# Two attention layers on 8 cores: opening matmuls padded to 128 rows, one input load, layer 1's softmax in one part

**Profiler page.** One profiled execution on the slowest core, in us unless ns is written; L12 is line 12 of the kernel. 1 busy time (PEld: TensorE's weight loads), 2 busy tenths in 40 slices (PEclk: granted clock), 3 DMA queues, 4 the chain that ended last, 5 costly groups with the idle time before them and its releaser, 6 DMA issues.

```text
span 62.2 us, 1335 instructions; the slowest of 8 cores (56.8 to 62.2 us)
## 1 busy us (share of the span) xinstructions
PE 57.8 (93%) x485; PEld 48.6 (78%) x485; DVE 37.2 (60%) x110; ACT 31.0 (50%) x70; POOL 10.1 (16%) x20
## 2 busy tenths in 40 slices
PE   0999999999999999999999999999999999999920
PEld 0657557879788988998998788988899898988700
DVE  1571562527365873399940849989989696106830
ACT  0624503530332480494743983647486597959300
POOL 4970688793000000000000000000000000000000
PEclk9999999999999999999999999999999999999999
DMA  0594000000000000000000000000000000000121
GB/s 0 121 172 98 0 0 0 0 0 0 0 0 0 11 0 0 0 0 0 0 5 11 0 0 0 5 0 0 0 0 11 0 0 0 0 0 11 21 42 21
DMA packets 1746, 0.82 MB, mean 13 GB/s; under 512 B 1187, under 2 KB 1612, under 8 KB 1740
## 3 DMA queue, kind: packets, MB, share of 16 engines
q1 hardware_dynamic: 1536, 0.64, 5.8%
q10 hardware_dynamic: 204, 0.10, 0.6%
HBM read 0.61 MB, written 0.13 MB: 12 GB/s over the span
## 4 chain that ended last, share of the span: by engine, by line
PE 93%; DVE 1%; issue 1%; DVEq 0%
PE o_ps L511 27%; PE ring_a L462 17%; PE ring_b L485 14%; PE o_ps L412 10%; PE ring_b L442 6%; PE ring_a L433 6%; PE ring_b L472 5%; PE ring_a L535 2%; PE ring_a L524 2%; PE ring_a L528 1%; PE ring_a L415 1%; PE ring_b L424 1%; PE ring_b L426 1%; DVE zeros L542 0%; DVE out_sb L679 0%
## 5 line engine op out<-in xcount | busy, mean ns | idle before, releaser
L591 DVE TENSOR_REDUCE mx_part<-ring_a 128x2 f32<-128x512 f32 x32 | 20.9, 687 | 6.7 <-PE ring_a L462 6.5
L359 ACT ACTIVATE probs<-ring_b 128x512 f32<-128x512 f32 x32 | 17.2, 597 | 3.8 <-PE ring_b L485 3.3
L511 PE MATMUL o_ps<-probs,vh 128*64 128x128 f32 x128 | 9.2, 296 | 0.0
L462 PE MATMUL ring_a<-x_st,g_st 98*128 98x256 f32 x32 | 8.6, 385 | 0.0
L511 PEld LDWEIGHTS o_ps<-probs,vh 128*64 128x64 f32 x128 | 7.6, 148 | 0.9 <-ACT probs L359 0.2
L511 PE MATMUL o_ps<-probs,tokens 128*64 128x128 f32 x128 | 8.1, 277 | 0.0
L412 PE MATMUL o_ps<-zeros 128*128 128x256 bf16 x27 | 6.1, 400 | 1.6 <-DVE zeros L542 1.6
L511 PEld LDWEIGHTS o_ps<-probs,tokens 128*64 128x64 f32 x128 | 6.9, 137 | 0.7 <-issue 0.3
L462 PEld LDWEIGHTS ring_a<-x_st,g_st 98*128 98x128 f32 x32 | 6.5, 267 | 0.9 <-issue 0.7
L462 PE MATMUL ring_a<-k_st,q_st 96*128 96x256 f32 x32 | 6.7, 306 | 0.0
L485 PE MATMUL ring_b<-g_st,x_st 98*128 98x256 f32 x32 | 6.4, 316 | 0.0
(11 more groups left out here) (70 smaller groups left out, 54.1 us busy)
## 6 DMA issues: line engine op xcount, KB each, us to landing
x_rep<-x_rep_in SPq DMA_DIRECT2D x2, 128.0 KB, 3.9
x_stats<-x_stats_in SPq DMA_DIRECT2D x1, 129.5 KB, 2.3
out<-out_sb SPq DMA_DIRECT2D x4, 32.0 KB, 1.9
pack_c<-pack_c_in SPq DMA_DIRECT2D x1, 109.5 KB, 3.5
ident<-ident_in ACTq DMA_DIRECT2D x1, 64.0 KB, 3.4
pack_b<-pack_b_in ACTq DMA_DIRECT2D x1, 29.4 KB
members<-members_in ACTq DMA_DIRECT2D x1, 4.0 KB
```

The lines of the kernel that those rows point to most:

```text
L359: nc.scalar.activation(probs[j % NP][:, :], bank_b(s)[:, :], ACT.Exp, scale=SCALE[l])._wait_ge(b_full, in_b(s) + 1).then_inc(b_free, 1)
L462: last = nc.tensor.matmul(bank[:, t * BLOCK:(t + 1) * BLOCK], queries[:, tile(b * BLOCK_TILES + t)], keys[:, block_cols(k)], start=True, s ...
L511: last = nc.tensor.matmul(o_ps[g % NO][q * VW:(q + 1) * VW, 0:BLOCK // 2], values, probs[O_ORDER.index(s) % NP][:, q0:q0 + BLOCK // 2], st ...
L591: nc.vector.reduce_max(mx_part[l][:, block_tiles(b), k:k + 1], bank_a(s)[:, :].rearrange("p (t k) -> p t k", k=BLOCK), AX)._wait_ge(a_full ...
```

**Old kernel.**

- measured time, median of 2 runs: 64.4 us (64.34 to 64.45)
- profiled execution, its own time: 63.68 us
- span of its slowest core (core 4): 62.2 us
- spans of the cores 0 to 7: 56.9, 56.8, 58.2, 61.7, 62.2, 62.1, 61.5, 60.1 us
- granted clock by the records, cores 0 to 7: 0.934, 0.938, 0.912, 1.000, 1.000, 1.000, 1.000, 0.886
- busy on core 4: TensorE, VectorE, ScalarE, GpSimd: 57.8 (93%), 37.2 (60%), 31.0 (50%), 10.1 us (16%)
- chain that ended last, on core 4: TensorE 93%

**Computes.**

```python
def layer0(x):                      # x: 8, 32, 32, 32 (B, H, W, C)
    h = group_norm(x, groups=8, eps=1e-3) * gamma + beta
    q, k, v = h @ wq + bq, h @ wk + bk, h @ wv + bv
    attn = softmax((q @ k.T) * C ** -0.5)        # 1024 x 1024 for each image
    return h + (attn @ v) @ wp + bp

def layer1(x):                      # d = 4
    q, k, v = x @ Wf + bf, x @ Wg + bg, x @ Wh + bh
    return gamma * (softmax(q @ k.T) @ v) + x
```

**Patch.**

- The weights `w_all` and the input `h` of G and V get 128 rows, of which rows 33 to 127 of the weights are zero; G gives 128 rows, and the stacks `x_st` and `g_st` of layer 0 have 128 rows, the further ones of the query stack zero.
- The second load of x (twice 32 channels, 1,024 tokens, in two halves) is gone. ScalarE, VectorE and GpSimd make the key stack, and VectorE makes h, from the load that serves the statistics, in which each quarter of the tokens has 32 partitions.
- Layer 1 has four jobs in place of six, so two maxima steps, two M, two T and the joins are gone. Fillers stand at the change of layers (Z5, Z5 and Z4, 14 matmuls), and the opening has 8, 4 and 5 in place of 9, 6 and 9.
- The weights for the tokens come with `pack_b` and are set by ScalarE, some memsets have moved between VectorE and GpSimd, and all orders are new.

```diff
-    ((0, (0, 1, 2)), (1, (0, 1, 2)), (0, (3,)), (1, (3,)), (2, (0, 1, 2, 3)), (3, (0, 1, 2, 3))),
+    ((0, (0, 1, 2, 3)), (1, (0, 1, 2, 3)), (2, (0, 1, 2, 3)), (3, (0, 1, 2, 3))),
...
-B_COLS, B_WIDTH = columns((("qn", KROWS), ("k0", XROWS), ("v0", KROWS), ("p0", VW)))
-C_COLS, C_WIDTH = columns((("turn", 2 * TURN), ("token", TOKEN), ("gamma", 1)))
+B_COLS, B_WIDTH = columns((("qn", KROWS), ("k0", P), ("v0", KROWS), ("p0", VW), ("token", TOKEN), ("gamma", 1)))
+C_COLS, C_WIDTH = columns((("turn", 2 * TURN), ("gamma", 1)))
...
-    "Z9@0 E0@0 Z6@0 N0@0 W0@0 Z9@0 G0@0 G3@0 G1@0 V1@0 S3@0 S0@0 V0@0 S1@0 S2@0 G2@0 V2@0 S7@0 M0@0 S6@0 S5@0 X0@0 "
-    "S4@0 X1@0 X2@0 S12@0 O0@0 O1@0 M1@0 S8@0 X3@0 S9@0 S10@0 X4@0 X5@0 S11@0 X6@0 S13@0 O2@0 O3@0 S15@0 M2@0 T0@0 "
-    "S14@0 X7@0 X8@0 X9@0 O4@0 O5@0 O6@0 O7@0 O8@0 O9@0 X10@0 X11@0 Y0@0 M3@0 T1@0 O10@0 O11@0 X12@0 X13@0 T2@0 S0@1 "
-    "Y1@0 O12@0 O13@0 Y2@0 X14@0 S1@1 X15@0 S2@1 S5@1 O14@0 O15@0 M0@1 S6@1 S4@1 T3@0 X0@1 X1@1 S10@1 X2@1 S9@1 M1@1 "
-    "O0@1 O1@1 O2@1 Y3@0 S8@1 X4@1 X5@1 S3@1 S11@1 X6@1 S7@1 O4@1 O5@1 O6@1 M2@1 S12@1 M3@1 M4@1 S15@1 X3@1 X7@1 "
-    "S13@1 X8@1 S14@1 T0@1 X9@1 O3@1 O7@1 M5@1 T1@1 T2@1 X10@1 X11@1 X12@1 O8@1 O9@1 O10@1 O11@1 X13@1 X14@1 T4@1 "
-    "X15@1 T3@1 O12@1 O13@1 O14@1 O15@1 Z3@0 T5@1 "
+    "Z8@0 E0@0 Z4@0 N0@0 W0@0 Z5@0 G0@0 G2@0 G1@0 V0@0 S0@0 S1@0 S2@0 V2@0 S3@0 G3@0 V1@0 M0@0 S4@0 S6@0 S7@0 X0@0 "
+    "X1@0 S5@0 X2@0 S9@0 O0@0 O1@0 M1@0 S10@0 S11@0 X3@0 S8@0 X4@0 X5@0 S15@0 O2@0 O3@0 O4@0 O5@0 M2@0 X6@0 T0@0 "
+    "X7@0 X8@0 S14@0 S12@0 X9@0 S13@0 O6@0 O7@0 O8@0 X10@0 T1@0 M3@0 X11@0 Y0@0 O9@0 O10@0 O11@0 Y1@0 X12@0 T2@0 "
+    "X13@0 X14@0 S0@1 S4@1 X15@0 S1@1 O12@0 O13@0 O14@0 O15@0 Y2@0 T3@0 S2@1 S6@1 Z5@0 Y3@0 Z5@0 S3@1 S7@1 S13@1 "
+    "Z4@0 M0@1 S5@1 S8@1 X0@1 X1@1 S9@1 X2@1 S11@1 M1@1 O0@1 O1@1 X3@1 X4@1 X5@1 S10@1 O2@1 O3@1 O4@1 M2@1 X6@1 X7@1 "
+    "S15@1 X8@1 S14@1 S12@1 X9@1 O5@1 O6@1 O7@1 M3@1 X10@1 T0@1 X11@1 T1@1 X12@1 O8@1 O9@1 O10@1 O11@1 X13@1 X14@1 "
+    "X15@1 T2@1 O12@1 O13@1 O14@1 O15@1 Z3@0 T3@1 "
 ).split()
...
-        h = sb("h", [KROWS, N])
-        x_st = sb("x_st", [XROWS, N], F32R)
-        g_st = sb("g_st", [XROWS, N], F32R)
+        key_scale = sb("key_scale", [P, 1])
+
+        w_all = sb("w_all", [P, P + VH])
+        h = sb("h", [P, N])
+        x_hi = sb("x_hi", [P, STATS], F32R)
+        x_st = sb("x_st", [P, N], F32R)
+        g_st = sb("g_st", [P, N], F32R)
...
-            sp.dma_start(x_stats[:, :], xq_in).then_inc(xq_loaded, 16)
-            sp.dma_start(x_rep[:, half(0)], x_in[:, half(0)]).then_inc(x_loaded[0], 16)
-            sp.dma_start(x_rep[:, half(1)], x_in[:, half(1)]).then_inc(x_loaded[1], 16)
+            sp.dma_start(x_stats[:, :], x_in).then_inc(x_loaded, 16)
...
+            act.wait_ge(x_loaded, 16)
+            nc.scalar.copy(x_st[0:C, block_cols(0)], x_stats[quarter(0), 0:STATS]).then_inc(hi_made, 1)
             nc.scalar.copy(avg[:, :], avg_ps[:, 0:P])._wait_ge(avg_full, 1).then_inc(avg_kept, 1)
+            nc.scalar.copy(x_st[0:C, block_cols(1)], x_stats[quarter(1), 0:STATS]).then_inc(hi_made, 1)
+            nc.scalar.copy(x_hi[2 * C:P, :], x_stats[2 * C:P, 0:STATS]).then_inc(hi_made, 1)
+            nc.scalar.copy(x_st[0:C, block_cols(2)], x_stats[quarter(2), 0:STATS]).then_inc(hi_made, 1)
+            nc.scalar.copy(x_st[0:C, block_cols(3)], x_stats[quarter(3), 0:STATS]).then_inc(hi_made, 1)
...
+                elif kind == "u":
+
+                    act.wait_ge(rows_set, 2)
+                    nc.scalar.copy(w_token[:, 0:VALUE[0]], w("token")[:, 0:VALUE[0]])._wait_ge(b_loaded, 16).then_inc(
+                        token_done, 1)
+                    nc.scalar.mul(w_token[:, slice(*VALUE)], w("token")[:, slice(*VALUE)], w("gamma")).then_inc(
+                        token_done, 1)
...
-                    nc.scalar.activation(g_st[:, block_cols(i)], bank_a("G" + s[1:])[0:XROWS, 0:BLOCK], ACT.Copy,
-                                         scale=gn_scale[0:XROWS, :])._wait_ge(
-                        a_full, in_a("G" + s[1:]) + 1).then_inc(hi_done, 1)
+                    if G_ORDER.index(s) == 0:
+                        act.wait_ge(key_made, 1)
+                    nc.scalar.activation(g_st[:, block_cols(i)], bank_a("G" + s[1:])[:, 0:BLOCK], ACT.Copy,
+                                         scale=key_scale[:, :])._wait_ge(
+                        a_full, in_a("G" + s[1:]) + 1).then_inc(g_made, 1)
...
-                    nc.tensor.matmul(nat_ps[0:KROWS, 0:XROWS], w("qn")[0:C, :], w("k0")[0:C, :], start=True,
+                    nc.tensor.matmul(nat_ps[0:KROWS, 0:P], w("qn")[0:C, :], w("k0")[0:C, :], start=True,
                                      stop=True)._wait_ge(b_loaded, 16)
-                    nc.tensor.matmul(nat_ps[0:KROWS, XROWS:XROWS + VW], w("v0"), w("p0"), start=True,
+                    nc.tensor.matmul(nat_ps[0:KROWS, P:P + VW], w("v0"), w("p0"), start=True,
                                      stop=True).then_inc(nat_full, 1)
                 elif kind == "G":
 
                     bank = bank_a(s)
                     wait_once(w_kept, 1)
                     h_ready(i)
-                    gate(nc.tensor.matmul(bank[0:XROWS, 0:BLOCK], w_nat, h[:, block_cols(i)], start=True, stop=True),
+                    gate(nc.tensor.matmul(bank[:, 0:BLOCK], w_nat, h[:, block_cols(i)], start=True, stop=True),
...
-            nc.vector.memset(k_st[:, :].bitcast(F32), 0.0).then_inc(fill_set, 1)
-
-            nc.vector.bn_stats(bn_parts[:, :], x_stats[:, Q_COLS["x"]])._wait_ge(xq_loaded, 16).then_inc(gn_step, 1)
+            nc.vector.memset(h[:, :], 1.0).then_inc(rows_set, 1)
+            nc.vector.memset(w_all[:, :], 0.0).then_inc(rows_set, 1)
...
+            def dup(b):
+                nc.vector.tensor_copy(x_st[X_DUP, block_cols(b)], x_stats[quarter(b), 0:STATS]).then_inc(dup_made, 1)
+
+            dup(0)
+            dup(1)
...
+            dup(2)
+            dup(3)
             dve.wait_ge(neg_mean_done, 1)
-            dve.wait_ge(pool_set, 4)
-            nc.vector.tensor_tensor(gn_scale[0:STACK, :], rstd[0:STACK, :], gn_w[0:STACK, 0:1], ALU.mult)._wait_ge(
+            nc.vector.tensor_tensor(gn_scale[:, :], rstd[:, :], gn_w[:, 0:1], ALU.mult)._wait_ge(
...
-                    nc.vector.tensor_scalar(h[0:C, block_cols(i)], x_rep[0:C, block_cols(i)], gn_scale[0:C, 0:1],
-                                            gn_shift[0:C, 0:1], ALU.mult, ALU.add)._wait_ge(
-                        x_loaded[i * BLOCK // HALF], 16).then_inc(h_made["dve"], 1)
-                elif kind == "l":
-
-                    nc.vector.tensor_tensor(x_st[X_LO, block_cols(i)], x_rep[0:C, block_cols(i)],
-                                            x_st[0:C, block_cols(i)].bitcast(F32), ALU.subtract)._wait_ge(
-                        hi_done, HI_ORDER.index(f"h{i * BLOCK // HALF}@0") + 1).then_inc(lo_made["dve"], 1)
+                    nc.vector.tensor_scalar(h[0:C, block_cols(i)], x_stats[quarter(i), 0:STATS],
+                                            gn_scale[quarter(i), 0:1], gn_shift[quarter(i), 0:1], ALU.mult,
+                                            ALU.add).then_inc(h_made, 1)
...
-            nc.gpsimd.memset(x_st[ONE:XROWS, :].bitcast(F32), 1.0)._wait_ge(pool_set, 1).then_inc(pool_set, 1)
-            nc.gpsimd.memset(h[C:KROWS, :], 1.0)._wait_ge(pool_set, 2).then_inc(pool_set, 1)
-            nc.gpsimd.memset(gn_scale[:, :], 1.0)._wait_ge(pool_set, 3).then_inc(pool_set, 1)
-            nc.gpsimd.memset(kq[:, :, :].bitcast(F32), 0.0)._wait_ge(pool_set, 4).then_inc(pool_set, 1)
-            pool.wait_ge(pool_set, 5)
+            nc.gpsimd.memset(x_st[ONE:P, :].bitcast(F32), 1.0)._wait_ge(pool_set, 1).then_inc(pool_set, 1)
+            nc.gpsimd.memset(key_scale[:, :], 1.0)._wait_ge(pool_set, 2).then_inc(pool_set, 1)
+            pool.wait_ge(pool_set, 3)
+
+            def low(b, high):
+
+                nc.gpsimd.tensor_tensor(x_st[X_LO, block_cols(b)], x_stats[quarter(b), 0:STATS], high,
+                                        ALU.subtract).then_inc(lo_made, 1)
+                pool.wait_ge(lo_made, b + 1)
+
+            pool.wait_ge(x_loaded, 16)
+            pool.wait_ge(hi_made, 1)
+            low(0, x_st[quarter(0), block_cols(0)].bitcast(F32))
+            pool.wait_ge(dup_made, 2)
+            low(1, x_st[quarter(1), block_cols(1)].bitcast(F32))
             nc.gpsimd.tensor_tensor(rstd[:, :], group_var[:, :], half_pow[:, :], ALU.pow)._wait_ge(
                 var_done, 1).then_inc(rstd_done, 1)
             pool.wait_ge(rstd_done, 1)
+            pool.wait_ge(hi_made, 3)
+            low(2, x_hi[quarter(2), :].bitcast(F32))
+            low(3, x_hi[quarter(3), :].bitcast(F32))
```

**Estimate beforehand.** TensorE, carrying the chain of waits from 1.6 us to the end, was taken as the bound. The sum 64.4 - 5 - 0.4 + 1.0 was put near 59.8 us; 59.2 was named for a possibly sooner rise, range 56.8 to 62.2.

**After the run.** The kernel after takes 60.15 us (median of 11 executions, 60.08 to 60.52) beside 64.32 us for the kernel before (median of 10, 63.27 to 64.45). The ratio of the two medians is 0.935. By either ratio the kernel is more than 2% faster. The profiled execution took 60.08 us.

What follows compares the result with a forecast made beforehand.

Steps and rivals of the forecast that it cites:

- an earlier rise on the slowest core: TensorE's chain up to the first O: the worst core's clock rises earlier, about 5 us saved.
- the shorter opening: Ahead of G: five fillers in place of nine give up to 0.9 us, partly taken back by work on x; 0.4 counted.
- a rise at 12 us on its slowest core: Before the first O: the worst core was allowed a clock rise at about 12 us, behind the 5 us saved.
- 2 us of loss kept: Up to the first O: with its rise at about 12 us the worst core keeps some 2 us of its loss.
- the cost of the fillers there: Change of layers: 14 fillers cost about 2.0 us at 0.143 each; the last part's wait may replace part.
- the removed transposes: Layer 1: two T at about 0.11 us go, with two M at 0.22, 0.7 us in all.
- the net loss: Change of layers: fillers against the M and T that go, 0.8 to 1.3 us lost; 1.0 in the sum.
- the hope of an earlier rise: Opening: the slowest core's earliest rise may be sooner than 12 us, so 59.2 us was taken, not 59.8.
- the depth doesn't matter: G and V, rival in the experiments: shorter opening and new orders bring the rise; 60.2 us with 33 rows; no chance given.

**Why the prediction was right, and where its terms were off.**

**The main cause: rows without data make TensorE fast earlier.** The prediction set core 4, which took 2.80 us for its first three G and 1.91 for its first 16 matmuls of O, beside core 0 with 1.50 and 1.02, and counted about 5 us from an earlier rise on the slowest core. The runs show from both sides that the 128 rows of the products of h with the query and key weight (G) and with the value weights (V) bring that rise. With only the 33 data rows in the kernel after, the time was 65.07 us in place of 60.15. With the padding put alone into the kernel before, it was 57.35 in place of 64.40. Both changes leave the number of columns and of matmuls as it was. Keeping the clock shows it too: the three cores of the kernel before that did these products fast at first (1.50 or 1.51 us for three G) fell to a granted clock of 0.50 to 0.53 over 12 to 17 us, and with the padding alone no core fell before 52 us. In the kernel after the slowest core becomes fast near 14 us (a step of two score matmuls costs 0.43 us at 12.8 and 0.24 at 14.8) and its first product with the values ends at 19.62 us in place of 25.03. The eight cores lie at 57.8 to 58.5 us, where they lay at 56.8 to 62.2: the time is that of the slowest, so what the change took away is the late rise of the unlucky ones. Why some cores were fast ahead of G in the kernel before and others not stays open. The fillers were slow at the start too: in the kernel before the first nine took 2.08 us, 0.23 each, and the last three 0.43, 0.14 each. By what the depth of the contraction moves the clock is not shown; that it did here, the times above show.

**How much comes ahead of the first product.** The prediction counted 5 us for the clock and 0.4 for the shorter opening, 5.4 in all; measured were 5.41 on the slowest core's chain. That the sum fits is luck, as both parts missed. The padding alone, with the opening of before, brought the end of the first product 6.41 us forward (25.03 to 18.62) and not 5, and everything else in the new opening took 1.00 us back (18.62 to 19.62). The 5 us were the author's estimate: no run shows a rise at 12 us on its slowest core, or 2 us of loss kept. In their place the runs showed the rise before 11.4 on the slowest core with the padding alone and near 14 in the whole change, and a first product that the depth alone brings forward by 5.08 us in the kernel after (24.70 to 19.62).

**The shorter opening was counted with the wrong sign.** The prediction took fewer fillers ahead of the first weights' matmul as a gain of 0.4 us. That matmul did start 0.33 us earlier, at 8.53 in place of 8.86 us. But with 9, 6 and 9 fillers put back into the kernel after, it started at 8.96, the first product ended 0.68 us earlier, and the time was 59.69 us (the ranges of executions, 59.35 to 60.17 and 60.08 to 60.52, still touch). The fillers are matmuls over 128 rows too; without them TensorE did less ahead of G and stood idle for 0.68 us just before it, and the rise that the padding brings came later: with the padding alone the first six matmuls of the query and key weight (three G, two passes each) took 2.51 us on the slowest core, in the kernel after 2.91. There no core was fast at that point (2.91 us on all eight), where three had been before (1.50 or 1.51) and all eight rose within these six with the padding alone (1.80 to 2.71 us from the first start to the last end). With layer 1 as before, the padding and the old opening took 57.35 us; the padding and the new opening, 58.50. The fillers explain part of this 1.15 us; how much the new preparation explains was not measured alone.

**Why G started only 0.33 us earlier with four fillers fewer right ahead of it.** In the kernel after, GpSimd subtracts the high parts of x while VectorE makes the statistics and h. The timeline of its slowest core shows them side by side (start us, us, engine, line):

```profile
3.99 0.72 POOL L705 TENSOR_TENSOR x_st<-x_stats,x_st 32x256 fp32r<-32x256 f32 x1 [1.68 <-ACT x_st L299]
4.06 0.67 DVE L558 TENSOR_TENSOR off_row<-bn_row,x_stats 128x1 f32<-128x1 f32 x1
7.52 1.58 POOL L705 TENSOR_TENSOR x_st<-x_stats,x_hi 32x256 fp32r<-32x256 f32 x2 [0.20 <-POOL rstd L714]
7.75 2.37 DVE L591 TENSOR_SCALAR h<-x_stats,gn_scale,gn_shift 32x256 f32<-32x256 f32 x4
```

The same two operations in the kernel before, on its slowest core:

```profile
4.10 0.16 DVE L548 TENSOR_TENSOR off_row<-bn_row,x_stats 128x1 f32<-128x1 f32 x1
7.43 1.39 DVE L574 TENSOR_SCALAR h<-x_rep,gn_scale,gn_shift 32x256 f32<-32x256 f32 x4
```

The subtraction of 128 x 1 took 0.67 us where it had taken 0.16, and ended at 4.73 us, beside 4.71 for GpSimd's; the four h took 2.37 us in place of 1.39, two of them 0.64 and 0.83 beside GpSimd, the others 0.40. The trace shows the longer times and not their cause. No run moved GpSimd's work away, so this is read from the trace and not shown by a change. It does not bear on the main cause.

**The change of layers cost more than counted.** The prediction set the cost of the fillers there against the removed transposes and took 0.8 to 1.3 us as the net loss; measured were 1.84 us on the chain. With layer 1's first blocks in two parts again, in the old orders, the stretch went back from 36.26 to 34.30 us and the time from 60.15 to 58.50. The 14 fillers took 1.56 us, less than counted; with 0.66 us of transposes gone that leaves 0.9. The rest was not in the sum. Most of it lies in seven score steps: around the fillers they took 0.33 to 0.39 us in place of 0.24 (0.71 us for two, 1.17 for three, 0.67 for two), 0.87 us more than seven at 0.24. Why they were slower is not shown.

**The fillers are not simply waste.** Without the 14 the kernel took 62.36 us: after two gaps of about half a microsecond each the granted clock of the slowest core was 0.50 from 38 to 44 us. In this form of layer 1 they pay for themselves. The form itself doesn't: in two parts and without fillers there no core's record shows a fall, and the time was 58.50 us.

**The total.** The prediction added its terms up to near 59.8 us; taken as written (64.4 less 5 and 0.4, plus 1.0) they give 60.0. It then named 59.2, and 60.15 was measured, within the range of 56.8 to 62.2. Lowering the sum on the hope of an earlier rise missed, since the rise came later than assumed; and that the sum lies so near is again luck, as the padding was worth 7.05 us, more than counted, and the rest of the change cost 2.80. That the depth doesn't matter is refuted: with the padding the time was 60.15 us, and where the depth was taken away it was 65.07.

**What to carry to other kernels.**

Where TensorE is the bound, compare the duration of one matmul form over the span and over the cores before counting instructions: on core 4 before, 16 matmuls of O that took 1.91 us to 25.03 and 1.02 later stood behind a busy share of 93%. At the same clock the contraction over few rows cost the same time as the one over 128 (2.91 us for the first three G with 33 rows and with 128), so padding it with zero weights was free on TensorE, and here it was worth 7.05 us of 64.40. Here 64 rows brought nothing. Test the parts of a bundled change alone: the padding by itself was 2.8 us better than the bundle.

**What the runs showed of the hardware.**

- A mean granted clock of 1.000 does not say that a core was fast all the time: the slowest core before has no record of a lower clock, and yet 16 matmuls of O took 1.91 us to 25.03 and 1.02 us later. The records did name a later drop (0.50 in the run without the fillers at the change of layers).
- Half the depth brought nothing: over 64 rows 64.99 us, over 33 rows 65.07, over 128 rows 60.15. With the padding alone the scores kept their 98 rows, and the clock, once up, stayed up (no record below 1.00 before 54 us).
- Two gaps of about half a microsecond, with little work between them, were followed by nearly 7 us at 0.50 of the clock on the slowest core and about half as long (3.4 us) on the others. With 14 fillers in that stretch all eight cores kept it (no record below 1.00 before 57 us).
- A VectorE operation on 128 x 1 elements took 0.67 us beside a GpSimd subtraction and 0.16 us without one (beside a GpSimd memset).
